# A planned clock for the second attention stage: which exponential a values step waits for, and when the scaling is issued

### Which function is being tuned?

```python
x = x + attn_a(layernorm(x))      # one head of width 1024, causal
x = x + ffn(layernorm(x))
x = x + attn_b(layernorm(x))      # 16 heads of 64, causal, ends in a layer norm
x = x + ffn(layernorm(x))

def attn_b(x, Wq, Wk, Wv, Wo, gamma, beta):
    q = einsum('bsd,hde->bhse', x, Wq)          # k and v alike
    scores = einsum('bhse,bhte->bhst', q, k)
    attn = softmax(where(causal, scores / sqrt(64), -inf))
    heads = einsum('bhst,bhte->bhse', attn, v)  # then joined to B, S, 1024
    y = x + heads @ Wo
    return (y - mean(y)) * rsqrt(var(y) + 1e-3) * gamma + beta
```

### What was edited?

There are three edits, all in the builder. The planned ends of the exponentials are kept for every step instead of in two slots: a score step waits in the plan for the exponential of step g - 2 as before, and a values step now for that of step g, where the slot that it read before had already been written by step g + 2. The planned pause ahead of an exponential is 0.1 instead of 0.15 us. The scaling is put off by 18.0 planned us after the copy instead of 16.5. Instructions, tiles and sizes stay the same.

```diff
-    exp_end, act_end = [0.0, 0.0], [0.0]
+    exp_end, act_end = {}, [0.0]
...
-        cx.tick(max(0.0, exp_end[g % 2] - cx.clock) + 0.42 * w_)
-        act_end[0] = exp_end[g % 2] = max(act_end[0], cx.clock + 0.15) + 0.19 + 0.853 * w_
+        cx.tick(max(0.0, exp_end.get(g - 2, 0.0) - cx.clock) + 0.42 * w_)
+        act_end[0] = exp_end[g] = max(act_end[0], cx.clock + 0.1) + 0.19 + 0.853 * w_
...
-        cx.tick(max(0.0, exp_end[g % 2] - cx.clock) + 0.43 * (512 - qo) / 512.0)
+        cx.tick(max(0.0, exp_end[g] - cx.clock) + 0.43 * (512 - qo) / 512.0)
...
         cx.defer(8.0, recip)
-        cx.defer(16.5, scale)
+        cx.defer(18.0, scale)
```

### What does the profiler show before the change?

How to read it: one execution, slowest core, us unless ns; L and a number is a source line. 1 busy time by engine, 2 the same in 40 slices (tenths; PEclk the granted TensorE clock), 3 DMA queues, 4 the chain that set the end, 5 groups by cost and what they waited for, 6 DMA issues and landing times.

```text
span 2908.9 us, 36979 instructions; the slowest of 8 cores (2898.7 to 2908.9 us)
## 1 busy us (share of the span) xinstructions
PE 2438.2 (84%) x13327; PEld 1124.0 (39%) x13546; DVE 1371.8 (47%) x2734; ACT 1502.0 (52%) x1951; POOL 330.7 (11%) x552
## 2 busy tenths in 40 slices
PE   4978889999998748777888989999999999698773
PEld 2545565566665513223333333333333333222221
DVE  3266666565554433456554554553444343222326
ACT  3222232223332202435565776778878888599650
POOL 0000000000000001322121211211110111011001
PEclk9989999999999969988998999999999999899885
DMA  9035342121111045543444333333233232212110
GB/s 295 17 80 131 92 105 66 62 85 58 51 52 37 23 123 156 147 126 119 130 126 137 111 119 124 113 104 124 88 101 130 77 106 75 93 41 71 45 45 29
DMA packets 152832, 277.18 MB, mean 95 GB/s; under 512 B 16657, under 2 KB 107793, under 8 KB 151122
## 3 DMA queue, kind: packets, MB, share of 16 engines
q1 hardware_dynamic: 140576, 248.55, 26.5%
q0 software_dynamic: 10240, 25.70, 4.0%
q10 hardware_dynamic: 1842, 0.54, 0.1%
HBM read 223.89 MB, written 67.37 MB: 100 GB/s over the span
## 4 chain that ended last, share of the span: by engine, by line
PE 62%; DVE 17%; DMA 10%; ACT 5%; issue 4%; POOL 1%; SPq 1%; ACTq 0%; DVEq 0%; POOLq 0%
PE AVB L1467 13%; PE SB L1437 9%; PE SA L766 7%; PE AV L807 6%; PE FB L1160 6%; ACT attB L1444 4%; DMA RB<-r_scr 3%; PE FA L568 3%; PE FA L583 3%; PE FB L1306 3%; DVE bnst L279 3%; PE FB L1235 3%; DMA r_scr<-DN 3%; DVE ff L371 1%; DVE lntA L302 1%
## 5 line engine op out<-in xcount | busy, mean ns | idle before, releaser
L1444 ACT ACTIVATE attB<-SB,negCB 128x1024 bf16<-128x1024 f32 (+3 forms) x1152 | 1153.4, 1062 | 429.4 <-PE SB L1437 424.7
L1467 PE MATMUL AVB<-attB,VB 128*65 128x512 bf16 (+3 forms) x2304 | 678.0, 377 | 44.3 <-DVE U L1487 27.6
L1437 PE MATMUL SB<-qrB,krB 64*128 64x512 bf16 (+3 forms) x2304 | 440.7, 377 | 35.7 <-ACT attB L1444 20.2
L775 ACT ACTIVATE attA<-SA,cst 128x256 bf16<-128x256 f32 x272 | 125.7, 466 | 399.4 <-PE SA L766 365.9
L1467 PEld LDWEIGHTS AVB<-attB,VB 128*65 128x65 bf16 x2304 | 225.0, 114 | 260.3 <-issue 140.6
L1437 PEld LDWEIGHTS SB<-qrB,krB 64*128 64x128 bf16 x2304 | 118.0, 93 | 496.6 <-issue 495.2
L1160 PE MATMUL FB<-BT,wrB 128*128 128x512 bf16 x965 | 275.6, 394 | 18.5 <-DVE kst L1132 8.3
L766 PE MATMUL SA<-qbA,XT 128*128 128x256 bf16 (+1 forms) x2176 | 276.2, 272 | 0.3
L807 PE MATMUL AV<-Va,attA 128*128 128x512 bf16 x997 | 266.0, 388 | 4.2 <-issue 1.0
L766 PEld LDWEIGHTS SA<-qbA,XT 128*128 128x128 bf16 x2176 | 210.8, 99 | 78.0 <-issue 2.7
L1456 POOL TENSOR_SCALAR_AFFINE_SELECT attB<-attB 128x256 bf16<-128x256 bf16 (+1 forms) x256 | 121.9, 480 | 974.7 <-ACT attB L1444 974.3
(11 more groups left out here) (156 smaller groups left out, 2263.1 us busy)
## 6 DMA issues: line engine op xcount, KB each, us to landing
xp<-x SPq DMA_DIRECT2D x64, 512.0 KB, 4.6
xs<-xp SPq DMA_DIRECT2D x32, 512.0 KB, 4.1
wrB<-wk_b_s SPq DMA_DIRECT2D x16, 1024.0 KB, 6.4
wrB<-wq_b_s SPq DMA_DIRECT2D x16, 1024.0 KB, 5.9
wrB<-wv_b_s SPq DMA_DIRECT2D x16, 1024.0 KB, 6.0
RB<-r_scr POOLq DMA_DIRECT2D x64, 256.0 KB, 3.6
wrB<-wo_b_s SPq DMA_DIRECT2D x16, 1024.0 KB, 5.9
xtB<-xs SPq DMA_DIRECT2D x32, 512.0 KB, 5.4
```

The source lines that it names most:

```text
L775: ex = E("scalar", lambda e_: e_.activation(a[:, qo:QA], bk[:, qo:QA], AF.Exp, bias=negC[:, par:par + 1]), mm, neg_ok[c], *att_free[sl])
L1437: mm = E("tensor", lambda e_, h=h: e_.matmul(bk[:, h, qo:512], kr[64 * h:64 * h + 64, s, kc * 128:(kc + 1) * 128], qr[64 * h:64 * h + 64, ...
L1444: ex = E("scalar", lambda e_: e_.activation(att[:, sl, :, qo:512], bk[:, :, qo:512], AF.Exp, bias=negC[i % 2][:, pr:pr + 1]), mm, neg_ok[i ...
L1467: mm = E("tensor", lambda e_, h=h: e_.matmul(AV[0:65, h, qo:512], VB[:, kc, 2 * pr + h, :], att[:, sl, h, qo:512], start=(n == 0), stop=(n ...
```

### How long did it take before?

| | |
|---|---|
| median of 3 runs | 2925.57 us (2921.25 to 3174.41) |
| the profiled execution | 2910.48 us |
| its span on the slowest core | 2908.9 us |
| PE busy | 2438.2 us, 84% |
| ACT busy | 1502.0 us, 52% |
| DVE busy | 1371.8 us, 47% |
| POOL busy | 330.7 us, 11% |
| mean of the granted TensorE clock by core | 0.927 to 0.932 |

### What was expected?

TensorE's queue was taken to set the end in the second half, ScalarE only in short runs. Some 23 us back less 3 us lost made 20 us, 2925.6 to 2906 us, range 2875 to 2932.

### Did it help?

Change in run time: -1.5%.

The changed kernel took 2884.16 us in the median of 4 runs against 2930.64 us for the kernel before, a ratio of 0.9846 with a 95% interval from 0.9802 to 0.9890. Measured a second time, on another occasion, the ratio was 0.9892 (0.9856 to 0.9928). Some executions of these kernels show a lower granted clock on the cores of a die or of both and take longer; the ratios leave them out, the medians in us do not, and the trace of experiment 1 is of such an execution, so its waits are a rough guide only. The two intervals overlap from 0.9856 to 0.9890. So the change is worth 1.1 to 1.5%, and the profiled executions agree: the span of the slowest core went from 2908.9 to 2877.2 us, the median core of either die from 2904 to 2872 and 2876 us.

A forecast was written before the change was run, and what follows sets the result against it.

The forecast's parts named there:

- the sum behind the forecast: Whole kernel: some 23 us back from 1550 to 2750 us, less 3 us before 1550, giving 20 us.
- VectorE reaches the scaling too early, and most of its 245 us of waiting goes: VectorE before the scaling: 245 us waiting for the reciprocals' broadcast, 52 times; most goes, mostly off TensorE's path.
- The planned clock is what made it early: Second half: plan charges 2.04 us a full step, will charge 1.25 to 1.75; 16.5 planned us passed after 10 to 14 real.
- four waits of TensorE from 1550 to 2750 us: Layer norm transposes 21.8 us, feed-forward part 14.0, sums' copy 11.2, scaling 10.7, together 58; a third to a half back.
- Before 1550 us the plan hardly changes, and the copy's 16.4 us may grow: Before 1550 us: fill over 1.2 us a step keeps the plan; the copy's waits may grow by a few us.
- The strongest way to the other side: Stage ends: held output projection and later layer norm chain leave unoverlapped work, 3 us in each of seven stages, about 2945 us.

The follow-up runs named there:

- experiment 1: Against the changed kernel, the scaling put back from 18.0 to 16.5 planned us, corrected clock and shorter pause kept; 0.9996 of the kernel before, 2929.83 us.

### Why the prediction came out as it did

The main cause: the scaling of each pair stands later in VectorE's queue, so that VectorE no longer stops in front of it for the broadcast while TensorE waits for the results queued behind. In the kernel before VectorE stood 242 us before the scaling, and in 33 of them TensorE stood too; the change left 11 of those 33 (medians of the cores). With the scaling put off from 16.5 to 22.0 us of the builder's planned clock, the clock itself left as it was, and nothing else changed, the kernel took 0.9837 of the time before (2878.97 us), no smaller a gain than the whole change's 0.9846 and, measured again, 0.9892; 14 of the 33 us were left there, and all waits of TensorE fell from 189 to 155 us (161 in the changed kernel).

- **Direction and total.** Forecast was a gain of 20 us, from 2925.6 to 2906. Measured were 31 us between the profiled spans, 46 us between the medians of the first comparison and 1.1% (some 31 us) in the second. The direction held, and the forecast gain was 0.4 to 0.65 of the measured one. The 2884 us lie inside the stated range of 2875 to 2932, in part by luck, since the sum behind the forecast drew on waits most of which did not come back.
- **VectorE reaches the scaling too early, and most of its 245 us of waiting goes.** Right in kind: 245.3 us became 112.8, a little over half. In stage 7, the last 512 queries, most of it stayed, 50.9 us before and 45.0 after (median of the cores).
- **The planned clock is what made it early.** Only half right. The corrected clock alone took some 86 us off that wait and left the time at 0.9996. With it on the deferred pieces alone (transfers, reciprocal and scaling) the time was 0.9955, on the filler's chain alone (layer norm and feed-forward part of the 512 queries before) 1.0045. The 1.5 us, which the prediction hardly counted, brought 0.9931 by themselves on the old clock.
- **The sum was drawn from the wrong place, and this is the step that failed.** The prediction took four waits of TensorE from 1550 to 2750 us, for the layer norm's transposes, the feed-forward part, the sums' copy and the scaling, 58 us together, as bound to planned delays or to a VectorE held up by the scaling, and expected a third to a half back. They gave 6 us. The kernel before shows why: on none of its eight cores did one of the first three, in that stretch, fall in a time in which VectorE stood before the scaling. The fourth did, 8.7 of its 10.7 us on the page's core, and it alone fell clearly, to 3.5. What came back were waits of TensorE for results of VectorE under several names: 28 us less in all, 16 of them before 1550 us, 4 from there to 2500 and 11 behind (medians of the cores, each stretch by itself). In the one case followed in the trace, near 1390 us, TensorE waited 8.47 us for an input of the feed-forward part, and in 6.3 us of that time VectorE stood before the scaling, with that input's instruction queued behind it.
- **"Before 1550 us the plan hardly changes, and the copy's 16.4 us may grow."** Wrong. The copy's waits fell to 12.2 us, and stage 1, the second 512 queries, went from 149.2 to 134.0 us. That the plan's clock changes little there fits: with the deferred pieces alone on the corrected clock and the scaling at 16.5, stage 1 took 150.2 us. What the sum left out is the added 1.5 us: 18.0 on the old clock brought stage 1 to 144.5, 22.0 on the old clock to 136.9 us.
- **The clock of TensorE was not in the sum.** The granted clock rose from 0.87 to 0.90 in stage 1, from 0.935 to 0.946 over stages 2 and 3 and from 0.93 to 0.95 in stage 7. How the gain divides between fewer stops and the higher clock was not separated.
- **The strongest way to the other side.** Part of it was real. The prediction feared that the output projection is held back and the layer norm's chain starts later, and set some 20 us for it. The chain on the corrected clock, with everything else as before, took 1.0045 of the time, 13 us. It sits in stages 2 and 3 and not in each stage. The hold on the output projection did not hurt: in stage 7 TensorE's wait for the scaling went from 10.7 to 1.0 us (median of the cores), and the stage got ten us shorter.
- **A misread row.** The prediction gave a full exponential 1062 ns. That is the mean over all widths; the full width takes 1130 ns on average. The sum does not use it.

What stays open: whether the chain's cost is still there with the scaling at 18.0 (the changed kernel measured again and the one with the chain left on the old clock both took 0.989), and why the later scaling on the old clock left 7.6 us of that wait in stage 7, where the corrected clock left 1.0.

### What carries over to other kernels?

In an in-order queue, an instruction that waits for a transfer also delays all behind it, and the waits of other engines are then booked on those. So before costing such a move, add up the time in which the limiting engine stands while that queue stands too (33 us of 242 here), not only the rows that name the moved instruction and its neighbours. A planned clock that serves two uses should be corrected for each use by itself: here the same correction gave 0.9955 in one and 1.0045 in the other, and one constant on the old clock was worth as much as all of it.

### What did the runs show of the hardware that was not expected?

VectorE's wait before the scaling and the kernel's time do not go together in proportion. With 86 us less of the wait the time was 0.9996 (the corrected clock alone), with 108 us less it was 0.9837 (the scaling at 22.0 on the old clock). In the kernel before, TensorE stood too in only 33 of the 242 us. Such a stop costs more than its own time, as the granted clock shows: around one of 8.47 us the granted clock was 0.72 over 11 us, and 0.80 over the next 10 us, in which TensorE was busy for 9.47; ahead of it it had been 0.92.
